# GpSimd's order of gathers and weight differences in a two-layer graph kernel: shorter series of gathers

## The diff under test

GpSimd's instructions stay the same, and their order changes. In the steps of half 0 the gathers run in series of two units (eight gathers) with t3 and then t1 and t2 between the series, where four units, one and one ran before. In half 1 t3 moves ahead of unit 3's gathers and t1, t2 ahead of unit 5's. On ScalarE the copies of the gathered weights and of the next indices come after the first two evictions of m7 rather than before them.

```diff
@@ weights_step (half 0)
                 pool.wait_ge(idx_copied, i + 1)
                 pool.nop(nofuse=True)
-                for c in range(4):
-                    weigh(c)
+                weigh(0)
+                weigh(1)
                 t3(next_q, next_i)
+                weigh(2)
+                weigh(3)
+                t1_t2(next_q, next_i)
                 weigh(4)
-                t1_t2(next_q, next_i)
                 weigh(5)
@@ rows_step (half 1)
                 t4(q, i)
                 gather(q - 1, e, PER, 1)
                 gather(q - 1, e, PER, 2)
+                t3(next_q, next_i)
                 gather(q - 1, e, PER, 3)
-                t3(next_q, next_i)
                 gather(q - 1, e, PER, 4)
+                t1_t2(next_q, next_i)
                 gather(q - 1, e, PER, 5)
-                t1_t2(next_q, next_i)
                 if not last:
                     gather(q - 1, e, PER, PER)
@@ one_step of ScalarE
                 m1_out(s, 1)
+                m7_out(s, 0)
+                m7_out(s, 1)
                 if w is not None:
                     weights_out(w)
                 if w is not None and q == 0 and (not isinstance(i, int) or i < AGG_PAIRS):
                     indices_in(w + 1)
-                m7_out(s, 0)
-                m7_out(s, 1)
```

## The computation

```python
agg  = segment_sum(x[src], edge_type * n + dst)          # 34 x 1250 sums
mean = agg / max(cnt, 1)
h1   = einsum('rni,rio->no', mean, W_rel) + x @ W_root + b_rgcn
xw   = h1 @ W_gcn
out  = segment_sum(xw[src] * dinv[src] * dinv[dst], dst) + xw * dinv**2 + b_gcn
x    = layernorm(x + out)
```

## Baseline

| | before |
|---|---|
| median of 3 runs | 3440.79 us (3440.04 to 3442.89) |
| the profiled execution's time | 3439.79 us |
| its span in the profile | 3437.9 us |
| PE busy | 3185.9 us (93%) |
| DVE busy | 2257.9 us (66%) |
| POOL (GpSimd) busy | 1635.9 us (48%) |
| ACT busy | 1454.2 us (42%) |

### Its profile

One profiled execution on the slowest core, in us unless ns is written; L12 is line 12 of the kernel. 1 busy time (PEld: TensorE's weight loads), 2 busy tenths in 40 slices (PEclk: granted clock), 3 DMA queues, 4 the chain that ended last, 5 costly groups with the idle time before them and its releaser, 6 DMA issues. The chain is left out here.

```text
span 3437.9 us, 59477 instructions
## 1 busy us (share of the span) xinstructions
PE 3185.9 (93%) x17127; PEld 1996.4 (58%) x17127; DVE 2257.9 (66%) x4636; ACT 1454.2 (42%) x2678; POOL 1635.9 (48%) x1373
## 2 busy tenths in 40 slices
PE   6989988887589999999999999999999998879998
PEld 4544457886355555555555666666666664435545
DVE  8999997758844444454554878788888764533324
ACT  3767745636423343343333545555554532000100
POOL 3730000000356656666622665656566535777771
PEclk9999999998799999999999999999999999989999
DMA  3020012011243333333333555656555545675551
GB/s 97 2 74 0 0 54 82 1 45 43 95 128 106 124 126 109 126 124 111 126 119 125 184 179 173 201 168 196 172 188 173 174 146 158 186 227 156 159 128 52
DMA packets 230649, 415.83 MB, mean 121 GB/s; under 512 B 37108, under 2 KB 179955, under 8 KB 230566
## 3 DMA queue, kind: packets, MB, share of 16 engines
q1 hardware_dynamic: 169696, 272.25, 23.0%
q0 software_dynamic: 60480, 142.01, 15.6%
q10 hardware_dynamic: 390, 0.50, 0.1%
HBM read 263.22 MB, written 151.32 MB: 121 GB/s over the span
## 5 line engine op out<-in xcount | busy, mean ns | idle before, releaser
L2172 PE MATMUL bank<-arena 128*128 128x384 f16 x3675 | 1201.4, 327 | 22.0 <-DVE arena L1716 12.1
L2174 PE MATMUL bank<-arena 128*128 128x384 f16 x3675 | 1200.0, 327 | 0.0
L2175 PE MATMUL bank<-arena 128*128 128x384 f16 x3675 | 1199.7, 326 | 0.0
L1141 ACT ACTIVATE arena<-bank,winv 128x384 f32<-128x384 f32 x700 | 401.8, 579 | 876.4 <-PE bank L2175 859.4
L1716 DVE SCALAR_TENSOR_TENSOR arena<-bank,winv,arena 128x384 f32<-128x384 f32 x525 | 317.5, 614 | 416.1 <-PE bank L2175 415.0
L2172 PEld LDWEIGHTS bank<-arena 128*128 128x128 f16 x3675 | 360.0, 98 | 275.0 <-DVE arena L1716 17.6
L2175 PEld LDWEIGHTS bank<-arena 128*128 128x128 f16 x3675 | 360.2, 98 | 238.5 <-issue 1.9
L2174 PEld LDWEIGHTS bank<-arena 128*128 128x128 f16 x3675 | 360.5, 98 | 232.8 <-issue 6.1
L749 POOL DMA_INDIRECT arena<-y_half,idx_now x360 | 400.2, 1112 | 174.0 <-issue 100.2
L1609 DVE SCALAR_TENSOR_TENSOR arena<-arena,wscale 128x1152 f16<-128x1152 f32 x245 | 366.7, 1532 | 171.9 <-ACT arena L1052 164.0
L736 POOL DMA_INDIRECT w_now<-rel_inv_dram,idx_now x360 | 342.5, 951 | 217.3 <-ACT idx_now L1126 116.6
(11 more groups left out here) (245 smaller groups left out, 4223.1 us busy)
## 6 DMA issues: line engine op xcount, KB each, us to landing
y_half<-arena SPq DMA_DIRECT2D x306, 384.0 KB
arena<-in_L_gnn_W_rel_dram SPq DMA_DIRECT2D x68, 1152.0 KB, 6.8
arena<-y_half,idx_now POOLq DMA_INDIRECT x720, 3.2
y_half<-arena SPq DMA_DIRECT2D x34, 294.0 KB
w_now<-rel_inv_dram,idx_now POOLq DMA_INDIRECT x360, 3.7
cT_dram<-arena SPq DMA_DIRECT2D x1, 5625.0 KB
arena<-cT_dram SPq DMA_DIRECT2D x9, 625.0 KB
arena<-in_x_dram SPq DMA_DIRECT2D x10, 384.0 KB, 10.7
```

The source lines that it names most:

```text
L1141: nc.scalar.activation(y[half][:, :, c * CQ:(c + 1) * CQ], acc, ACT.Copy, scale=scale).then_inc(r_copied, 1)
L2172: nc.tensor.matmul(acc, h, w_hi[m - 1][:, k, :], start=fresh and k == 0, stop=False, skip_group_check=True)
L2174: nc.tensor.matmul(acc, h, w_lo[m - 1][:, k, :], start=False, stop=False, skip_group_check=True)
L2175: ins = nc.tensor.matmul(acc, l, w_hi[m - 1][:, k, :], start=False, stop=k == KH - 1, skip_group_check=True)
```

## Forecast, written ahead of the run

The prediction took TensorE as the bound in both halves. Half 0 at zero and half 1 at 0.6 us for each of 15 steps, about 10 us in all, gave 3450 us, range 3434 to 3484.

## Measured

The edit cost 1.0% of the run time.

| | before | after |
|---|---|---|
| median of 6 runs | 3442.34 us (3440.04 to 3443.78) | 3478.70 us (3473.47 to 3482.43) |
| the profiled execution's time, its span | 3439.79, 3437.9 us | 3479.39, 3477.5 us |
| PE busy | 3185.9 us (93%) | 3194.7 us (92%) |
| the 17 steps of half 0, from t4 to t4 | 897.1 us | 898.1 us |
| the 17 steps of half 1, from t4 to t4 | 1006.1 us | 1041.4 us |

The ratio is 1.0105, 95% interval [1.0092, 1.0118]: slower by about 36 us. The loss lies in half 1, in the 15 steps that gather rows. An undisturbed one took 59.96 us before, and they take 60.8 to 66.7 now.

What follows compares the result with a forecast made beforehand.

Steps and rivals of the forecast that it cites:

- The mechanism as forecast: Half 1: unit 3's gathers behind t3's load wait delay ScalarE's conversion, m1's eviction and m6; slower by over 0.2%: chance 0.50.
- The sum: Half 1: m6's waits against the load's earlier arrival, taken as 0.6 us for each of 15 steps, about 10 us.
- a wait of 0.9 us in the common step: Half 1: m6, begun at 2409.4 before, would wait until m1's eviction ends at 2410.3, if the load lands as before.
- the 4 us of the one long step: Half 1: TensorE's m6 would wait about 4 us in the step where t3 waited 7.12 us for the load.
- The 2 us: Half 1: the weights' load, no longer sharing DMA engines with unit 3's rows, would gain an estimated 2 us.
- 4.4 us in the sum: Half 1, unit 3's fourth gather to m6: landing 3.2 us, conversion 0.6, eviction of m1 0.58.
- a rival of the prediction: Half 1: the load gains over 3 us, rows come in time, nothing waits: 3441 us; within 0.2% had chance 0.42.
- a price of zero: Half 0: copies come 2.9 us later, covered by GpSimd's 3.75 us wait before t4; no cost.

## Afterwards

### Why the prediction was right in kind and too small

**The outcome and its cause.** The change made the kernel slower by 1.05% [0.92%, 1.18%], 3478.7 against 3442.3 us. The main cause is the place of t3, GpSimd's first difference of the next weights, which waits for their load: in half 1 it now stands ahead of the row gathers of unit 3 (a unit is four gathers of edge rows). With that move alone the kernel took 3477.9 us. TensorE then waits 25 to 26 us in all for ScalarE in the 15 steps of half 1 that gather rows, and its clock falls to 1.2 GHz for some 14 to 17 us in the profiles, which costs up to 9 us more.

**The mechanism as forecast was right.** The prediction said: unit 3's gathers stand behind t3's wait; ScalarE converts the rows before it evicts (copies out of its bank) the product m1; and TensorE's product m6 waits for that eviction. It gave a slowdown of over 0.2% a chance of 0.50. The trace shows each link: in one step GpSimd stood 10.8 us, ScalarE 5.5 us in three waits for the rows, TensorE 1.83 us. Two runs bear it out. A sum of the same size in t3's place, without the wait for the load, cost nothing (ratio 1.0006, interval [0.9996, 1.0015]). Moving ScalarE's conversion behind two evictions removed TensorE's 25 us of waits for ScalarE and cut the loss to 0.44%, though other waits took some of their place.

**The size was off: 10 us forecast, 36 measured.** The sum had 0.6 us for each of the 15 steps; TensorE's waits for ScalarE measured 1.7 us a step (25.1 over 15). The 0.6 was not worked out: a wait of 0.9 us in the common step, less 2 us by which the load would come earlier once unit 3's rows no longer travel beside it, leaves nothing, and the 4 us of the one long step leave 2. The 2 us was an estimate that named no row, and it was nearly right: t3 began on average 26.7 us into a step and not 28.4.

The term that was mis-sized is the time from the issue of unit 3's fourth gather to the start of m6: 4.4 us in the sum (3.2 for the row to land, 0.6 for its conversion, 0.58 for the eviction), and 6.0 measured (mean of the 15 steps, 5.0 to 8.9). Here is the step of that sum, ninth of the 15; first t4, which opens the step, in the kernel before; then the same step after, on GpSimd (t4, t3 and the fourth gather of unit 3) and on TensorE (m6):

```profile
2371.92 2.64 POOL L714 TENSOR_TENSOR arena<-arena 128x1152 f32<-128x1152 f32 x1 [5.79 <-DVE arena L1609]
```

```profile
2392.26 2.63 POOL L714 TENSOR_TENSOR arena<-arena 128x1152 f32<-128x1152 f32 x1 [7.60 <-DVE arena L1611]
...
2418.52 2.63 POOL L700 TENSOR_TENSOR arena<-arena 128x1152 f32<-128x1152 f32 x1 [9.94 <-DMA arena<-in_L_gnn_W_rel_dram]
...
2425.06 0.95 POOL L749 DMA_INDIRECT arena<-y_half,idx_now  x1 [0.30 <-issue]
```

```profile
2431.22 0.34 PE L2174 MATMUL bank<-arena 128*128 128x384 f16 x1 [1.53 <-ACT arena L1143]
```

From the fourth gather to m6 it took 6.16 us, 1.8 more than the sum had, and t3 began 26.26 us into the step and not 27.45 (at 2399.37 in the kernel before), 1.2 earlier. The forecast of 0.9 with these two put right is 1.5 us, and 1.53 were measured.

Most of the difference, as far as the rows tell, is the landing of the gathered rows. The prediction took 3.2 us, the page's median over all 720 gathers of the kernel. In the step around 2172 us of the changed kernel, ScalarE's first three conversions of unit 3, each of which started when its row was there, began 3.6, 4.7 and 5.1 us after the issue of their gathers (the fourth followed without a wait, so its landing does not show). The stretch with the row gathers alone had a median of 4.0 us before, and in the changed kernel, from 1895 to 2831 us:

```profile
arena<-y_half,idx_now POOLq DMA_INDIRECT x356, 4.5
```

**A term was missing: the clock.** The sum counted waits only. At three of the waits, of 1.98, 2.36 and 4.06 us, the granted clock went from 2.4 to 1.2 GHz for 3.4 to 6.8 us. These stretches cost up to 6.8 of the 35.4 us that half 1 lost in the profiled run.

**That the time fell inside the stated range is in part luck.** It lies 5 us under the top of 3434 to 3484 us, and neither the sum nor a rival of the prediction leads that far.

**A second loss was not seen.** The prediction gave the move of t1 and t2 ahead of unit 5's gathers no price. Alone it took 3455.4 us, ratio 1.0046 [1.0029, 1.0062]: t1 then begins 35.9 us into a step (mean) and not 41.4, while VectorE still prepares unit 3, and VectorE's compares of 0.28 us take as much as 3.2 us and end with GpSimd's sums. TensorE waited 10.8 us for the numbers behind them. What counts is where that happens: over 1.5 us took 11 of the 360 compares of half 1 in the kernel before, 25 with t1 and t2 moved alone, and 39 with the added sum ahead of unit 3's gathers, which cost nothing. The two losses do not add (35.4 and 14.6 us alone, 36.4 together): with t3 late, t1 begins at 39.3 us, and VectorE is mostly past unit 3 by then; waits for its low parts were 1.8 us in the full change, against 10.8 with t1 and t2 moved alone.

The Trainium skill ("SBUF — State Buffer", section "SBUF: two separate sides") describes an exclusive lock on a port pair that GpSimd shares with VectorE's instructions in a two-port mode or with two inputs in SBUF: the instruction that starts first holds it to its end and the other is fully blocked. The trace agrees in that compares of 0.28 us ended with GpSimd's sums of 2.63 and 3.04 us. It does not bear out who comes first: in the changed kernel with t3 put back, 10 of the 25 long compares have a recorded start 0.2 to 0.45 us ahead of the sum with which they end, as the one from 2295.43 has ahead of t1 from 2295.68. In which mode the compare runs, no run shows.

**Half 0 was right.** The forecast was a price of zero for the new order of half 0 and ScalarE's later copies, since GpSimd's idle time there covers the delay. Alone they measured a ratio of 1.0004 [0.9994, 1.0014], and GpSimd's idle time before its last difference t4 fell from 3.75 to 1.17 us a step: the delay was there, and it was covered.

**What stays open.** About 2 us of half 1's loss are neither idle time between matmuls nor half clock, and no run shows what they are. Why the clock falls after some waits of about 2 us and not after others (1.98 and 2.44 us in one run) was not tried. Nor was t3's wait for the load without its sum: the 2.6 us of t3 stand between the end of that wait and unit 3's gathers, so they are part of the delay, though the same sum without the wait cost nothing.

### What to carry to other kernels

Before an instruction that waits for a transfer is moved ahead of others in one engine's order, read when the things behind it are needed, not how busy the engine is: GpSimd was busy 48% of the time, and a wait that was harmless behind four gathers cost 1% ahead of them. Take a transfer's landing time from the stage where it counts and not from the page's median over the whole kernel (3.2 us there, 4.0 to 4.5 here). And two engines that block each other have to be looked at together: where GpSimd's sums fall matters by what VectorE does in that moment.

### What the runs showed of the hardware that was not expected

VectorE's f16 compare of 128x128 went from 0.28 to as much as 3.19 us when GpSimd ran a 128x1152 f32 subtraction at the same time, while one of GpSimd's subtractions beside it took 3.04 us in place of 2.63. TensorE's granted clock fell to 1.2 GHz for 3.4 us directly behind a wait of 1.98 us, with 34 us at 2.4 GHz without a wait ahead of it; a wait of 2.05 us in the kernel before and one of 2.44 us in the changed kernel had no such effect.
